# Causal attention with F32R part pairs, two heads to a product, and one order over all head groups

## What was changed

Queries and keys are now stored as two F32R parts (high and the rest). Three stacked parts per head (48 rows, and two for the maximum) fit into 64 rows, so two heads lie on the two row halves and are issued as two products into two neighbouring PSUM banks. The six banks become three slots of two. One maximum and one exponential each cover two heads; the causal mask is added by two half-height products for each head. One plan, made from assumed durations, orders all 32 units (group, query block), the last group from its last block down. Sums are transposed and divided with the queries on the partitions; the projection runs once per token tile, after the last group. Constants are made during the split stage. The normed stream's buffer is released during attention.

```diff
+STK = 3 * DH + 2
+MAX_ROW = 32
+PART_ROWS = (0, DH, MAX_ROW + 2)
+Q_PAIR = (0, 0, 1)
+K_PAIR = (0, 1, 0)
+KR = 12
+QR = 5
+PR = 3
+SLOTS = 3
+PAIR_LOADS = 16 * 2 * len(PART_ROWS)
...
+                        nc.scalar.copy(parts[:, j, 0, :], ps[:, j, :]).then_inc(s.high, 1)
...
+                        nc.vector.tensor_tensor(parts[:, j, 1, :], ps[:, j, :], parts[:, j, 0, :].bitcast(F32),
+                                                ALU.subtract).then_inc(s.low, 1)
...
+def attention_units():
+    return [(g, i) for g in range(NG - 1) for i in range(NB)] + [(NG - 1, i) for i in reversed(range(NB))]
+def key_cols(i, kt):
+    return max(0, kt - TB * i) * P
...
+    FILL, MASK, PV, SWITCH, LAND, FETCHED = 0.22, 0.06, 0.92, 0.1, 0.25, 6.0
+    maxima = [(n, c, qt, p) for n, (g, i) in enumerate(units) for c in range(i + 1) for qt in range(TB)
+              for p in range(2)]
...
+    while at_s < len(scores) or sums or outs or norms or tails:
+        open_slot = free[slot % SLOTS] <= pe
+        m_ok, s_ok = open_slot and can_max(), open_slot and can_score()
+        if m_ok and dve - pe < 1.0:
+            n, c, qt, p = maxima[at_m]
+            g, i = units[n]
+            w = QB if c < i else (qt + 1) * P
+            plan.append(("max", n, c, qt, p))
+            pe += FILL * (0.25 + 0.75 * w / QB) + (2 * MASK if c == i else 0)
+            dve = max(dve, pe + LAND) + 0.064 + 2 * w / 960
+            free[slot % SLOTS] = dve + 0.1
+            slot += 1
+            at_m += 1
+            if at_m == len(maxima) or maxima[at_m][0] != n:
+                plan.append(("rows", n))
+                dve += 0.9
+                turns.append((dve, n))
+        elif turns and turns[0][0] <= pe and open_slot:
+            n = turns.pop(0)[1]
+            plan.append(("turn", n))
+            pe += 1.0 + 2 * SWITCH
+            act = max(act, pe + LAND) + 1.9
+            free[slot % SLOTS] = act + 0.1
+            slot += 1
+            turned_at[n] = act + 0.1
+        elif s_ok and act - pe < 0.8:
+            n, kt, p = scores[at_s]
+            g, i = units[n]
+            w = QB - key_cols(i, kt)
+            plan.append(("score", n, kt, p))
+            pe += FILL * (0.25 + 0.75 * w / QB) + (2 * MASK if kt >= TB * i else 0)
+            act = max(act, pe + LAND) + 0.066 + 2 * w / 1200
+            free[slot % SLOTS] = act + 0.1
+            slot += 1
+            at_s += 1
...
+        elif sums and sums[0][0] <= pe and (sums[0][2] or out_at.get(sums[0][1] - 1, 1e9) <= pe):
+            _, n, kt = sums.pop(0)
+            g, i = units[n]
+            plan.append(("pv", n, kt))
+            pe += PV * (QB - key_cols(i, kt)) / QB + 2 * SWITCH
...
         prob = sb("prob", [P, PR, G, QB])
+        heads = sb("heads", [P, NT, D])
         pmax = sb("pmax", [P, 2, TB * G, NB])
         mx, low = sb("mx", [P, TB * G]), sb("low", [P, TB * G])
-        rows = sb("rows", [P, 2, TB * G, 2], BF16)
+        rows = sb("rows", [P, RR, TB * G, 2], BF16)
         oT = sb("oT", [P, 2, QB])
-        rden, aT = sb("rden", [P, QB]), sb("aT", [P, QB])
-        wo = sb("wo", [P, NG, D])
-        spread = sb("spread", [P, P])
-        identb = sb("identb", [P, P], BF16)
-        mask_q = sb("mask_q", [P, P], BF16)
-        mask_k = sb("mask_k", [P, P], BF16)
-        psS = ps("psS", [P, SR, QB])
+        rden = sb("rden", [P, TB, G, 1])
+        aT = sb("aT", [P, D])
+        psS = ps("psS", [P, SLOTS, 2, QB])
         psO = ps("psO", [P, QB])
         psM = ps("psM", [P, QB])
-        with stage(nc, name + "_prep", "filled made wo_in") as (block, s):
...
+                        w = QB if c < i else (qt + 1) * P
+                        for b in range(2):
+                            stack = slice(64 * b, 64 * b + STK)
+                            mm = nc.tensor.matmul(psS[:, slot, b, 0:w], Q[n % QR][stack, p, qt * P:(qt + 1) * P],
+                                                  K[stack, ring % KR, p, 0:w], start=True, stop=c < i,
+                                                  skip_group_check=True)
+                        for half in range(2 if c == i else 0):
+                            for b in range(2):
+                                side = slice(64 * b, 64 * b + 64)
+                                mm = nc.tensor.matmul(psS[:, slot, b, w - P:w], hot[side, half, :],
+                                                      mask_q[side, half, :], start=False, stop=half == 1,
+                                                      skip_group_check=True)
+                        mm.then_inc(s.s_ready, 1)
+                    elif kind == "turn":
+                        pe.wait_ge(s.rows_ready, n + 1)
+                        for p in range(2):
+                            for b in range(2):
+                                at = 64 * b + MAX_ROW
+                                for qt in range(TB):
+                                    mm = nc.tensor.matmul(psS[at:at + 2, slot, p, qt * P:(qt + 1) * P],
+                                                          rows[:, n % RR, qt * G + 2 * p + b, :], identb[:],
+                                                          start=True, stop=True)
+                        mm.then_inc(s.st_ready, 1)
+                    elif kind == "score":
+                        _, n, kt, p = ev
+                        g, i = units[n]
+                        ring = g * NB + kt // TB
+                        if kt == 0 and p == 0:
+                            pe.wait_ge(s.st_done, act_unit["turn", n] + 1)
+                        q0, k0 = key_cols(i, kt), kt % TB * P
+                        diagonal = kt >= TB * i
+                        for b in range(2):
+                            stack = slice(64 * b, 64 * b + STK)
+                            mm = nc.tensor.matmul(psS[:, slot, b, q0:QB], K[stack, ring % KR, p, k0:k0 + P],
+                                                  Q[n % QR][stack, p, q0:QB], start=True, stop=not diagonal,
+                                                  skip_group_check=True)
+                        for half in range(2 if diagonal else 0):
+                            for b in range(2):
+                                side = slice(64 * b, 64 * b + 64)
+                                mm = nc.tensor.matmul(psS[:, slot, b, q0:q0 + P], hot[side, half, :],
+                                                      mask_k[side, half, :], start=False, stop=half == 1,
+                                                      skip_group_check=True)
+                        mm.then_inc(s.st_ready, 1)
+                    elif kind == "pv":
+                        kt = ev[2]
+                        g, i = units[n]
+                        pe.wait_ge(s.st_done, act_unit["score", n, kt, 1] + 1)
+                        if kt == 0:
+                            if n:
+                                pe.wait_ge(s.out_done, n)
+                            else:
+                                pe.wait_ge(s.o_zero, 1)
+                        q0 = key_cols(i, kt)
+                        for h in range(G):
+                            mm = nc.tensor.matmul(psO[32 * h:32 * h + DH + 1, q0:QB], V[:, kt, g * G + h, :],
+                                                  prob[:, prob_unit(n, kt) % PR, h, q0:QB], start=(kt == 0),
+                                                  stop=(kt == TB * (i + 1) - 1), skip_group_check=True)
+                        mm.then_inc(s.pv_done, 1)
...
+                    elif kind == "norm":
+                        pe.wait_ge(s.out_done, n + 1)
+                        for t in range(TB):
+                            mm = nc.tensor.transpose(psM[:, t * P:(t + 1) * P], oT[:, n % 2, t * P:(t + 1) * P],
+                                                     m.ident[:])
+                        mm.then_inc(s.norm_ready, 1)
...
+                        nc.scalar.activation(prob[:, k % PR, 2 * p:2 * p + 2, q0:QB],
+                                             psS[:, slot_unit[ev] % SLOTS, :, q0:QB], ACT.Exp,
+                                             scale=DH ** -0.5).then_inc(s.st_done, 1)
...
+                            last = nc.scalar.copy(Q[n % QR][at], psS[at, slot_unit[ev] % SLOTS])
...
+                        nc.vector.tensor_reduce(pmax[:, n % 2, qt * G + 2 * p:qt * G + 2 * p + 2, c],
+                                                psS[:, slot_unit[ev] % SLOTS, :, 0:w], AX.X, ALU.max)\
+                            .then_inc(s.s_used, 1)
...
+                        nc.vector.reciprocal(rden[:], turned[:, :, :, DH:DH + 1]).then_inc(s.rden_done, 1)
+                        dve.wait_ge(s.rden_done, norm_unit[ev] + 1)
+                        nc.vector.tensor_tensor(heads[:, i * TB:(i + 1) * TB, g * G * DH:(g + 1) * G * DH]
+                                                .rearrange("p t (h r) -> p t h r", h=G), turned[:, :, :, 0:DH],
+                                                bc(rden[:], [P, TB, G, DH]), ALU.mult).then_inc(s.normed, 1)
...
```

(235 more changed lines are left out.)

324 lines of the change are left out of this document (124 added, 200 removed).

## The computation

```python
def _L1_attn_ref(x, WQ, WK, WV, WO):          # x: layer norm of the stream
    Q = _split_heads(x @ WQ.T, 16)
    K = _split_heads(x @ WK.T, 16)
    V = _split_heads(x @ WV.T, 16)
    scores = jnp.einsum('bhqd,bhkd->bhqk', Q, K) / jnp.sqrt(jnp.float32(16))
    scores = jnp.where(causal, scores, NEG)
    m = jnp.max(scores, axis=-1, keepdims=True)
    e = jnp.exp(scores - m)
    attn = e / jnp.sum(e, axis=-1, keepdims=True)
    out = jnp.einsum('bhqk,bhkd->bhqd', attn, V)
    out = jnp.swapaxes(out, -3, -2).reshape(*x.shape[:-1], -1)
    return out @ WO.T
```

## The kernel as it stood

| what | us |
|---|---|
| median of the timed runs | 4357.22 |
| span of the profiled execution | 4335.5 |
| TensorE busy | 3506.3 (81%) |
| VectorE busy | 2925.4 (67%) |
| ScalarE busy | 2070.6 (48%) |
| first and last start of a row maximum | 1791.2 and 3671.5 |
| TensorE busy in 3,720 to 3,760 (attention's end) | 33.00 of 40 |
| TensorE busy in 3,760 to 3,780 | 2.88 of 20 |

### Profiler output for the unedited kernel

The page is one execution under the profiler, slowest core; times in us unless marked ns, Lnnn a source line. Parts: engine busy times, 40 slices in busy tenths (PEclk is TensorE's granted clock), DMA queues, the critical chain, the costliest instruction groups (busy, mean ns, idle before and its releaser), DMA issues. The chain is left out here.

```text
span 4335.5 us, 72124 instructions
## 1 busy us (share of the span) xinstructions
PE 3506.3 (81%) x25066; PEld 2060.6 (48%) x25066; DVE 2925.4 (67%) x5502; ACT 2070.6 (48%) x4273; POOL 451.7 (10%) x635
## 2 busy tenths in 40 slices
PE   4865999457459975799998999799997999727995
PEld 2831777346259974333323333233323333217995
DVE  5664566766765546789928997389937998375555
ACT  2634333135124432456674667556683667603441
POOL 0310112312012201100000000000000000002210
PEclk7987899778669997799998999899997999858997
DMA  6415667054122212300001000100001000003323
GB/s 231 151 60 119 71 69 75 3 178 143 39 90 103 98 69 96 112 16 12 1 1 41 15 5 1 27 23 12 1 1 41 15 5 1 20 20 118 110 90 129
DMA packets 236376, 261.37 MB, mean 60 GB/s; under 512 B 18912, under 2 KB 216416, under 8 KB 235872
## 3 DMA queue, kind: packets, MB, share of 16 engines
q1 hardware_dynamic: 225376, 228.77, 20.1%
q0 software_dynamic: 10752, 29.37, 1.9%
HBM read 183.88 MB, written 74.19 MB: 60 GB/s over the span
## 5 line engine op out<-in xcount | busy, mean ns | idle before, releaser
L1604 DVE TENSOR_REDUCE attn_pmax<-attn_psS 128x1 f32<-128x512 f32 (+3 forms) x2304 | 1318.7, 636 | 148.0 <-PE attn_psS L1511 84.2
L1582 ACT ACTIVATE attn_prob<-attn_psS 128x512 f32<-128x512 f32 (+3 forms) x2304 | 1141.9, 567 | 557.1 <-PE attn_psS L1532 421.9
L1511 PE MATMUL attn_psS<-attn_K,attn_Q 96*128 96x512 bf16 (+3 forms) x2304 | 795.1, 378 | 88.9 <-DMA attn_Q<-qk_parts 67.0
L1532 PE MATMUL attn_psS<-attn_Q,attn_K 98*128 98x512 bf16 (+3 forms) x2304 | 790.4, 369 | 31.7 <-DVE attn_pmax L1604 31.1
L1549 PE MATMUL attn_psO<-attn_prob,attn_V 128*32 128x512 f32 (+3 forms) x4608 | 584.6, 576 | 4.6 <-ACT attn_oT L1593 4.6
L1532 PEld LDWEIGHTS attn_psS<-attn_Q,attn_K 98*128 98x128 bf16 x2304 | 216.3, 98 | 666.8 <-DVE attn_pmax L1604 284.1
L1511 PEld LDWEIGHTS attn_psS<-attn_K,attn_Q 96*128 96x128 bf16 x2304 | 225.0, 100 | 323.6 <-DVE attn_pmax L1604 120.6
L1623 DVE RECIPROCAL attn_rden<-attn_psM 128x512 f32<-128x512 f32 x32 | 107.1, 3348 | 271.5 <-PE attn_psM L1557 271.5
L1491 POOL TENSOR_TENSOR attn_aT<-attn_oT,attn_rden 128x512 f32<-128x512 f32 x32 | 40.4, 1262 | 1884.2 <-DVE attn_rden L1623 1884.2
L1549 PEld LDWEIGHTS attn_psO<-attn_prob,attn_V 128*32 128x32 f32 x4608 | 95.5, 108 | 177.1 <-ACT attn_prob L1582 119.6
L1941 DVE TENSOR_TENSOR favor_a<-favor_psA,favor_mask 128x512 f32<-128x512 f32 x128 | 82.2, 683 | 125.7 <-PE favor_psA L1783 125.7
(11 more groups left out here) (626 smaller groups left out, 5757.7 us busy)
## 6 DMA issues: line engine op xcount, KB each, us to landing
x_normed<-in_L_ffn_w SPq DMA_DIRECT2D x32, 1024.0 KB, 6.3
tokens<-x_normed SPq DMA_DIRECT2D x16, 1024.0 KB, 4.5
x_normed<-expert_outs SPq DMA_DIRECT2D x16, 1024.0 KB, 10.4
x_normed<-in_L_ffn_wg SPq DMA_DIRECT2D x16, 1024.0 KB, 5.0
x_normed<-in_L_ffn_wu SPq DMA_DIRECT2D x16, 1024.0 KB, 7.4
x_normed<-in_L_ffn_wd SPq DMA_DIRECT2D x16, 1024.0 KB, 5.5
qk_parts<-favor_split_parts SPq DMA_DIRECT2D x32, 384.0 KB, 2.7
favor_qs<-qk_parts SPq DMA_DIRECT2D x96, 128.0 KB
```

The costliest lines, as they stand in the source:

```text
L1511: mm = nc.tensor.matmul(psS[:, u % SR, 0:n], Q[i % QR][0:STACK, h, qt * P:(qt + 1) * P], K[0:STACK, h, c * QB:c * QB + n], start=True, sto ...
L1532: mm = nc.tensor.matmul(psS[:, u % SR, q0:QB], K[:, h, kt * P:(kt + 1) * P], Q[i % QR][:, h, q0:QB], start=True, stop=not diagonal, skip_g ...
L1582: nc.scalar.activation(prob[:, k % PR, h, q0:QB], psS[:, ps_unit[ev] % SR, q0:QB], ACT.Exp, scale=DH ** -0.5).then_inc(s.st_done, 1)
L1604: nc.vector.tensor_reduce(pmax[:, i % 2, qt * G + h, c:c + 1], psS[:, u % SR, 0:n], AX.X, ALU.max).then_inc(s.s_used, 1)
```

## Forecast, written ahead of the run

VectorE was to bound attention: about 1,290 us of work at 86% busy gives 1,500 us, saving 500 of 2,000, plus about 10 in preparation. Predicted 3,850 us, range 3,740 to 4,030.

## Measured

The kernel now needs 2.4% more time.

The changed kernel takes 4458.26 us (median of 4 runs, 4441.6 to 4471.3) against 4353.94 of the kernel before beside it: a ratio of 1.0239, 95% interval [1.0217, 1.0261]. It is slower by 104 us. Attention holds all of it. From the first score product to the start of the last addition to the stream it ran from 1,790.7 to 3,759.4 us before, and runs from 1,797.1 to 3,874.1 now: 1,969 and 2,077 us.

A forecast was written before the change was run, and what follows sets the result against it.

The forecast's parts named there:

- The step that failed: Attention: VectorE becomes the bound, and at about 86% busy the single ordered run over all groups takes 1,500 us.
- VectorE 1,290 us: VectorE in attention: 1,152 pair maxima come to about 1,230 us; with small work left, about 1,290 us.
- without three restarts: Attention: one ordered run over all groups avoids the handovers between head groups, where VectorE was busy only 22.48 of 100 us.
- The readers' sums: Attention's PSUM readers: VectorE about 1,290 us in all, ScalarE's exponentials near 1,100 us.
- TensorE's: TensorE in attention: maxima and scores some 550 us, value products near 500, masks and turns 130: about 1,180 us.
- The value products, put near 500: TensorE in attention: the value products stay unchanged, near 500 us of the 1,180.
- The ten us expected from the preparation: Preparation before attention: saves about 10 us more, beside the 500 of 2,000 saved in attention.
- TensorE's 0.24 us: TensorE in attention: an F32R product of 512 columns takes about 0.24 us, from 176 ns for 320 columns.
- The rival that was named: Attention: row halves run serially, F32 weight loads unhidden, 4.5 us per key tile, run 4,760 us; slower by over 0.2%: 0.05.

The follow-up runs named there:

- run 4: Not a follow-up run: the text has only "median of 4 runs", the timings of the changed kernel against the kernel before: 4458.26 us, ratio 1.0239.

## Review

### Why the prediction was wrong

The forecast was 3,850 us, faster; the kernel took 4458.26, 104 us more than before.

**The main cause of the slower run is the new order of the work.** Its plan issues row maxima whenever VectorE has little queued and lets them run up to about 150 pairs ahead of the scores, until the query buffers, or once the ring of key blocks, are full. Then there are no maxima left to issue, and VectorE is busy 25 to 38 of 100 us in four stretches, the last of which ends with 11.69. With nothing changed but a limit of 72 pair maxima on the lead, the kernel took 4247.98 us, 0.9758 of the kernel before against 1.0239 without the limit. By these ratios that is 209 us less than the changed kernel, and faster than before.

**The step that failed** is the one from the engines' sums to a time: VectorE 1,290 us, taken as busy 86%, hence 1,500 us "without three restarts". VectorE was busy 1,308.54 us of attention's 2,078, which is 63%, and did not become the bound. That one order runs over all groups was read as no starvation. How the plan chooses between a maximum and a score was not read at all. The plan adds up its own assumed durations: they end at 1,838 us for this order and at 1,716 with the limit of 72, so the changed code itself stood well above 1,500. Maxima were busy 1,252.7 us between 1,798 and 3,706, the starts of the first and the last, so 66%; then attention went on without them until 3,874.

**The readers' sums held, TensorE's did not.** A maximum over two heads' 512 columns took 1,221 ns (1.2 us was forecast), exponentials 1,074.0 us in all (near 1,100), and the two row halves do run together: pairs start 0.23 us apart at the full clock (0.24). But TensorE, forecast at 1,180 us, was busy 1,704.76 of attention's 2,078, though a pair that stands alone counts as 0.50 us there. The value products, put near 500, were busy 665.0; they had been 584.6 in the kernel before. And where value products follow a pair, they start 0.42 us behind it and not 0.23, a cost that the sum left out. The ten us expected from the preparation didn't come: the first score product starts at 1,797.1 us, before at 1,790.7.

**The clock was left out of the sum.** TensorE's 0.24 us holds at the full clock; the mean granted clock of attention fell from 0.95 to 0.86, and at the half clock the value products of a key tile take 1.91 us instead of 1.05. A useless product on one row half ahead of most fills of a score slot, the order kept, brought 4341.34 us: 122 us less. But with the order limited, the same filler saved only 24 us more (4220.7), and there the clock was 0.92 to 1.00 from 2,100 to 3,600 without a filler. So most of the clock's loss comes with the greedy order and is not a second, separate one. By the same figures some 98 of the limit's 209 us can be had by lifting the clock instead; the other 111 cannot.

**The rival that was named is refuted.** Serial row halves with weight loads in the open would have cost 4.5 us a key tile and 4,760 us; the halves overlap. Slower it was, for another reason.

**What remains.** Even the best of these runs is 370 us above the forecast. With the order limited, attention took 1,867 us, not 1,500, and VectorE was busy 1,343.87 of them, 72%. In the middle a key tile takes 3.03 us: an exponential holds a slot, the next maximum waits for it, the value products stand behind that maximum, and the next score behind them. VectorE works 2.46 of these 3.03 us, 81%, at the full clock. Giving back each bank on its own left the round at 3.09 us (4277.92 us in all): the second half of the pair still waits for the second exponential, and the value products stand behind it. Whether more slots or another place for the value products would shorten the round, no run here shows; the cause of these last 370 us is read from the trace and not shown by a run.

### What to carry to other kernels

When several engines come out nearly equal, the sum of the busiest is not a time: read the rule that orders the work, or run it, and ask for each engine when it runs out. Two streams that share slots and must stay balanced need a bound on the lead; here 72, one full block's 64 pair maxima and a few, was the only value tried. An engine that is given less work and waits more may lose its clock, as TensorE did here (0.95 to 0.86); look at the granted clock by stretch ahead of pricing its products.

### What the runs showed of the hardware that was not expected

Adding 2,016 products whose result is unused made the changed kernel 2.7% faster (1.0239 to 0.9958). They add work to TensorE, 0.36 us from fill to fill instead of 0.23; what rose is the mean granted clock, from 0.86 to 0.95 in 1,800 to 3,800. The same number of full-height fillers cost 0.4 us each among row-half pairs instead of the 0.11 expected, and made the kernel 4.6% slower (1.0239 to 1.0708), though the clock rose to 0.96 there.
